# A transformer block: the second attention's keys and queries laid into row strips by DMA

**Profile.** How to read it: one execution, slowest core, us unless ns; L and a number is a source line. 1 busy time by engine, 2 the same in 40 slices (tenths; PEclk the granted TensorE clock), 3 DMA queues, 4 the chain that set the end, 5 groups by cost and what they waited for, 6 DMA issues and landing times. The chain is left out here.

```text
span 656.0 us, 18668 instructions
## 1 busy us (share of the span) xinstructions
PE 576.5 (88%) x5499; PEld 419.0 (64%) x5500; DVE 495.1 (75%) x1261; ACT 428.3 (65%) x897; POOL 322.1 (49%) x417
## 2 busy tenths in 40 slices
PE   2978999999999998889868999999679999996354
PEld 2547989989899896888854566666435555553102
DVE  3988777777777774276868777777788888884797
ACT  2865878778778788355545666666437777776244
POOL 3713777777767778455215777767551111113002
PEclk9989999999999999799969999999979999999555
DMA  9000000000000000600000000000000000000001
GB/s 222 6 1 2 3 2 0 0 0 0 0 0 0 0 0 2 226 9 1 1 1 17 18 17 18 18 18 18 9 1 3 1 1 1 1 2 1 0 1 64
DMA packets 11257, 11.26 MB, mean 17 GB/s; under 512 B 4299, under 2 KB 9942, under 8 KB 10806
## 3 DMA queue, kind: packets, MB, share of 16 engines
q1 hardware_dynamic: 11222, 10.83, 5.9%
HBM read 7.55 MB, written 1.05 MB: 13 GB/s over the span
## 5 line engine op out<-in xcount | busy, mean ns | idle before, releaser
L430 POOL TENSOR_TENSOR p_lo<-p,p_hi 128x512 f16<-128x512 f32 x128 | 147.8, 1157 | 78.9 <-ACT p L406 78.9
L404 ACT ACTIVATE p_hi<-bank 128x512 f16<-128x512 f32 x128 | 76.5, 597 | 39.7 <-PE bank L358 36.2
L1366 DVE TENSOR_REDUCE neg_max<-bank 128x2 f32<-128x512 f32 x128 | 84.7, 687 | 13.1 <-PE bank L1259 10.8
L1346 ACT ACTIVATE arena_v<-bank 128x512 f32<-128x512 f32 x128 | 76.0, 599 | 24.1 <-PE bank L1276 21.8
L449 DVE TENSOR_REDUCE neg_max<-bank 128x2 f32<-128x512 f32 x128 | 86.5, 679 | 0.5
L1192 POOL TENSOR_TENSOR mix<-mix,arena_v 128x256 f32<-128x256 f32 x96 | 70.1, 730 | 23.8 <-DVE arena_v L1145 18.9
L406 ACT ACTIVATE p<-bank 128x512 f32<-128x512 f32 x128 | 75.7, 591 | 0.0
L440 DVE TENSOR_TENSOR t_lo<-bank,t_hi 96x512 f16<-96x512 f32 x64 | 43.9, 686 | 39.3 <-ACT t_hi L412 39.2
L1073 ACT ACTIVATE arena_v<-bank 128x256 f32<-128x256 f32 x128 | 49.1, 384 | 37.0 <-DVE arena_v L1145 28.2
L356 PE MATMUL bank<-t_hi,ctx_halves 97*128 97x256 f16 x256 | 70.2, 274 | 2.0 <-ACT p L406 2.0
L357 PE MATMUL bank<-t_lo,ctx_halves 96*128 96x256 f16 x256 | 69.8, 273 | 0.0
(11 more groups left out here) (267 smaller groups left out, 1519.9 us busy)
## 6 DMA issues: line engine op xcount, KB each, us to landing
arena_v<-in_f_w SPq DMA_DIRECT2D x1, 2048.0 KB, 7.7
arena_o<-k_mix SPq DMA_DIRECT2D x64, 32.0 KB, 1.9
xres<-in_x SPq DMA_DIRECT2D x1, 1024.0 KB, 12.5
out<-xres SPq DMA_DIRECT2D x4, 256.0 KB, 2.1
arena_o<-in_ctx_t SPq DMA_DIRECT2D x1, 768.0 KB, 7.4
arena_v<-in_ctx_tok SPq DMA_DIRECT2D x1, 768.0 KB, 4.5
arena_o<-in_l_wq_t SPq DMA_DIRECT2D x1, 512.0 KB, 9.0
wo<-in_l_wo SPq DMA_DIRECT2D x1, 512.0 KB, 12.4
```

Source lines behind the costliest of these rows:

```text
L404: nc.scalar.activation(p_hi[:, s % RING, :], score_bank[r][:, :], ACT.Exp, scale=SCALE0)
L430: nc.gpsimd.tensor_tensor(p_lo[:, r, :], p32[:, s % 2, :], p_hi[:, r, :], ALU.subtract).then_inc(lo_ready, 1)
L1346: nc.scalar.activation(p1[:, s % RING1, :], score_bank[s % 2][:, :], ACT.Exp, scale=SCALE1).then_inc(p1_ready, 1)
L1366: nc.vector.tensor_reduce(neg_max1[:, g, QT * j:QT * j + QT], max_bank[s % 2][:, :].rearrange("p (q k) -> p q k", q=QT), AX.X, ALU.max, ne ...
```

**Timings so far.**

| what | before |
|---|---|
| time, median of 3 runs | 657.83 us |
| profiled execution, its own time | 657.81 us |
| span of the profile | 656.0 us |
| TensorE matmuls busy | 576.5 us (88%) |
| VectorE / ScalarE / GpSimd busy | 495.1 / 428.3 / 322.1 us |
| expert loop and its end (340.6 to 479.8 us on the profile's axis), GpSimd: the 96 later sums of the experts, mean; the 16 powers, mean | 730 ns; 550 ns |
| second attention, 480.5 to 590.0 us: busy TensorE / VectorE / ScalarE | 107.40 / 95.56 / 79.93 us |

**Reference program.**

```python
x = x + _L0_xattn_ref(_layernorm(x), ctx_768, ...)      # 16 heads of 64
x = x + _L0_ffn_ref(_layernorm(x), ...)                 # mixture of 8 experts, top 2
x = x + _L1_xattn_ref(_layernorm(x), ctx_768, ...)      # 16 heads of 8
x = x + _L1_ffn_ref(_layernorm(x), ...)                 # quantized gated layer

def _L1_xattn_ref(x, xf, q_w, q_b, k_w, k_b, v_w, v_b, ln_g, ln_b, tln_g, tln_b):
    B, T, D = x.shape
    N, H = xf.shape[1], 16
    dh = D // H
    xn = _layernorm(x, ln_g, ln_b)
    xfn = _layernorm(xf, tln_g, tln_b)
    q = (xn @ q_w + q_b).reshape(B, T, H, dh)
    k = (xfn @ k_w + k_b).reshape(B, N, H, dh)
    v = (xfn @ v_w + v_b).reshape(B, N, H, dh)
    att = jnp.einsum('bthd,bnhd->btnh', q, k) / np.float32(np.sqrt(dh))
    w = jax.nn.softmax(att, axis=2)
    return jnp.einsum('btnh,bnhd->bthd', w, v).reshape(B, T, D)
```

**Modification.** Keys are projected once for all tokens, at the end of the preparation stage, as four products of 512 columns into one bank, without slots, and split into two halves. Twelve transfers then lay the halves into the slots of a tile that GpSimd has filled with ones; the zeroed copies and ScalarE's zero writes are gone. Queries are projected once for every second token tile as one product of 256 columns, split, and laid into their slots by twelve transfers a sequence. In the second attention each product contracts over its head's 24 or 25 rows alone, in its strip of partitions, and the halves of a head's scores alternate with those of a later head's maxima, on another strip. TensorE's steps of that stage are written out instead of looped.

```diff
-        k_rows = sb2("k_rows", [C + 1, GT, 4, ROWS])
-        k_arr = sb2("k_arr", [C + 1, GT, 4 * ROWS])
-        q_rows = sb2("q_rows", [D, GT, 4, ROWS])
-
-
-        q_arr = sb2("q_arr", [D, GT, 4 * ROWS])
-        qb_rows = sb2("qb_rows", [1, GT, 4, ROWS])
+        k_rows = sb2("k_rows", [C + 1, 4, DH1, GT])
+        k_arr = sb2("k_arr", [C + 1, D])
+        q_rows = sb2("q_rows", [D, 4, DH1, GT])
+
+
+        q_arr = sb2("q_arr", [D, D])
+        qb_rows = sb2("qb_rows", [1, 4, DH1, GT])
+        k_hi, k_lo = ctx_hi, ctx_lo
+        k_place = arena_o[:, 0:GT * N // 2].bitcast(F16).rearrange("p (g n) -> p g n", g=GT)
...
+                sp.wait_ge(keys_ones, GT)
+                sp.wait_ge(k_lo_ready, NT // 4)
+                for j in range(4):
+                    for a, half in enumerate((k_hi, k_hi, k_lo)):
+                        sp.dma_start(k_place[ROWS * j + DH1 * a:ROWS * j + DH1 * a + DH1, :, :],
+                                     half[ROWS * j:ROWS * j + ROWS, :]).then_inc(k_placed, 16)
...
+                    if 0 <= i - K_AT < NT // 4:
+                        n = i - K_AT
+                        pe.wait_ge(v1_read, NT // 4)
+                        wait(pe, k_lo_ready, n)
+                        nc.tensor.matmul(side_bank[1][:, :], k_arr[:, :], zc_t[:, 512 * n:512 * n + 512], start=True,
+                                         stop=True).then_inc(k_done, 1)
...
+                    if 0 <= i - K_AT < NT // 4:
+                        n = i - K_AT
+                        act.wait_ge(k_done, n + 1)
+                        nc.scalar.activation(k_hi[:, 512 * n:512 * n + 512], side_bank[1][:, :],
+                                             ACT.Copy).then_inc(k_hi_ready, 1)
...
-                    if i in (3, 4, 5):
+                    if i == 3:
                         act.wait_ge(ld4, 160)
-                        act.wait_ge(rows_zero, 4)
-                        w = slice(DH1 * (i - 3), DH1 * (i - 3) + DH1)
                         for dst, src in ((k_rows, kw_ext), (q_rows, qw), (qb_rows, qb_row)):
-                            nc.scalar.activation(dst[:, :, :, w], src[:, :].rearrange("p (g j d) -> p g j d", g=GT, j=4),
+                            nc.scalar.activation(dst[:, :, :, :], src[:, :].rearrange("p (g j d) -> p j d g", g=GT, j=4),
...
+                    if 11 <= t < 11 + GT:
+                        pool.wait_ge(o_t_done, GT * N * 2 // (H0 * DH0 * 4))
+                        nc.gpsimd.memset(k_place[:, t - 11, :], 1.0).then_inc(keys_ones, 1)
...
+                    if 0 <= i - K_AT < NT // 4:
+                        n = i - K_AT
+                        dve.wait_ge(k_hi_ready, n + 1)
+                        nc.vector.tensor_tensor(k_lo[:, 512 * n:512 * n + 512], side_bank[1][:, :],
+                                                k_hi[:, 512 * n:512 * n + 512], ALU.subtract).then_inc(k_lo_ready, 1)
...
+        q_hi, q_lo = (arena_o[:, (GT + n) * N // 2:(GT + n + 1) * N // 2].bitcast(F16) for n in range(2))
...
-                        if has(k, r) and e == AT_KEYS:
-                            wait(pe, k_mixed, k * 2 + r)
-                            wait(pe, q_mixed, k * 2 + (r - LAG_Q))
-                            pair(kq_bank, k_arr, zc_t, k, r).then_inc(k_done, 1)
...
-                        if has(k, r - LAG_Q) and e == AT_QUERIES:
-                            if has(k, r):
-                                pe.wait_ge(k_mixed, k * 2 + (r + 1))
-                                wait(pe, q_mixed, k * 2 + (r - LAG_Q))
-                            pe.wait_ge(z2t_read, k * 2 + (r - 2 - r % 2))
-                            pair(q_bank(k, r), q_arr, z2_t, k, r - LAG_Q).then_inc(q_done, 1)
+                        if queries_at(k, r) and e == AT_QUERIES:
+                            wait(pe, q_lo_ready, k + (r - LAG_Q) // 2)
+                            pe.wait_ge(z2t_read, k * 2 + (r - 2))
+                            nc.tensor.matmul(q_bank[:, 0:S], q_arr[:, :], z2_t[:, query_tokens(k, r)], start=True,
+                                             stop=True).then_inc(q_done, 1)
...
-                        if has(k, r) and e == AT_ZERO:
-                            g = 2 * (r % 2)
-                            nc.scalar.activation(k_zeros[:, :, g:g + 2, bass.ds((k + r // 2) * (S // 2), S // 2)],
-                                                 zero[:, 0:1].unsqueeze(2).unsqueeze(3).to_broadcast([P, 4, 2, S // 2]),
-                                                 ACT.Copy).then_inc(k_zeroed, 1)
-                        if has(k, r) and e == AT_KEYS:
-                            act.wait_ge(k_done, k * 2 + (r + 1))
-                            wait(act, k_mixed, k * 2 + (r - 1))
-                            nc.scalar.activation(k_half[:, r % 2, :, :], kq_bank[:, :].rearrange("p (g n) -> p g n", g=2),
-                                                 ACT.Copy).then_inc(k_half_ready, 1)
...
+                        if queries_at(k, r) and e == AT_QUERIES:
+                            act.wait_ge(q_done, k + ((r - LAG_Q) // 2 + 1))
+                            nc.scalar.activation(q_hi[:, query_tokens(k, r)], q_bank[:, 0:S], ACT.Copy).then_inc(q_hi_ready, 1)
...
+                                act.wait_ge(k_placed, 192)
...
+                        if queries_at(k, r) and e == AT_QUERIES:
+                            dve.wait_ge(q_hi_ready, k + ((r - LAG_Q) // 2 + 1))
+                            nc.vector.tensor_tensor(q_lo[:, query_tokens(k, r)], q_bank[:, 0:S], q_hi[:, query_tokens(k, r)],
+                                                    ALU.subtract).then_inc(q_lo_ready, 1)
...
-                for placed in k_placed:
-                    sp.wait_ge(placed, 64 * NT // 2)
+                for b in range(B):
+                    tokens = slice(S * b, S * b + S)
+                    sp.wait_ge(q_lo_ready, b + 1)
+                    wait(sp, q_placed[b % 2], 192 * (b // 2))
+                    for j in range(4):
+                        for a, half in enumerate((q_hi, q_lo, q_hi)):
+                            sp.dma_start(q_mix[ROWS * j + DH1 * a:ROWS * j + DH1 * a + DH1, :, tokens],
+                                         half[ROWS * j:ROWS * j + ROWS, tokens]).then_inc(q_placed[b % 2], 16)
...
-                def maxima(b, s):
-                    g, j = (s // 4) % GT, s % 4
-                    wait(pe, max1_read, count(b, s) - 1)
-                    for q in range(QT):
-                        last = nc.tensor.matmul(max_bank[s % 2][:, S * q:S * q + S],
-                                                q_mix[:, g, bass.ds((b + s // H1) * S + P * q, P)],
-                                                k_mask[:, j, g, bass.ds((b + s // H1) * S, S)], start=True, stop=True)
-                    last.then_inc(max1_done, 1)
+                def maximum(s, q):
+                    g, at = (s // 4) % GT, s // H1 * S
+                    rows = slice(ROWS * (s % 4), ROWS * (s % 4) + SHIFT_ROW)
+                    if q == 0:
+                        if s % H1 == 0:
+                            pe.wait_ge(q_placed[s // H1 % 2], 192 * (s // (2 * H1) + 1))
+                        wait(pe, max1_read, s - 1)
+                    last = nc.tensor.matmul(max_bank[s % 2][:, S * q:S * q + S], q_mix[rows, g, at + P * q:at + P * q + P],
+                                            k_place[rows, g, at:at + S], start=True, stop=True)
+                    if q == QT - 1:
+                        last.then_inc(max1_done, 1)
...
-                def scores(b, s):
-                    g, j = (s // 4) % GT, s % 4
-                    if j == 0:
-                        pe.wait_ge(shift1_row[(s // 4) % 2], b * 32 + 16 * (s // 8 + 1))
-                    wait(pe, p1_ready, count(b, s) - 1)
-                    for k in range(QT):
-                        last = nc.tensor.matmul(score_bank[s % 2][:, S * k:S * k + S],
-                                                k_mask[:, j, g, bass.ds((b + s // H1) * S + P * k, P)],
-                                                q_mix[:, g, bass.ds((b + s // H1) * S, S)], start=True, stop=True)
-                    last.then_inc(scores1_done, 1)
+                def score(s, k):
+                    g, at = (s // 4) % GT, s // H1 * S
+                    rows = slice(ROWS * (s % 4), ROWS * (s % 4) + SHIFT_ROW + 1)
+                    if k == 0:
+                        if s % 4 == 0:
+                            pe.wait_ge(shift1_row[(s // 4) % 2], 16 * (s // 8 + 1))
+                        wait(pe, p1_ready, s - 1)
+                    last = nc.tensor.matmul(score_bank[s % 2][:, S * k:S * k + S], k_place[rows, g, at + P * k:at + P * k + P],
+                                            q_mix[rows, g, at:at + S], start=True, stop=True)
+                    if k == QT - 1:
+                        last.then_inc(scores1_done, 1)
...
+                pe.wait_ge(k_placed, 192)
 
                 def step(b, s):
```

(135 more changed lines are left out.)

3 lines of the change are left out of this document (removed).

**Outcome.** The kernel now needs 9.9% more time.

The changed kernel took 722.76 us, the kernel before 657.62 us (medians of 4 runs each; for the kernel before, a fourth run of 657.42 us has come to the three above): 1.0987 times as long, 95% interval 1.0955 to 1.102. The profiled execution's span is 721.1 us, 65.1 us more than before.

A forecast was written before the change was run, and what follows sets the result against it. TensorE was taken to bound the expert loop, VectorE to be the next limit in the second attention; -21.5 + 14 + 5 - 7 = -9.5 us gave about 648 us, range 637 to 659.

The forecast's parts named there:

- the way to the other side: Strips in the second attention don't overlap, key chain wholly at lower clock plus issues takes 20 us: about 661 us; slower 0.16.
- expert loop -21.5 us: Mixture-of-experts loop: key products gone (13.8 us), query products merged (7.7 us); GpSimd stays below TensorE's new 6.3 us a tile.
- the join ahead of it +14: Between preparation and expert loop: key chain some 10 us, twelve issues 7.3 us; loop starts about 14 us later.
- the join behind it +5: Between expert loop and second attention: twelve query issues add 7.3 us, shorter last product saves 2 to 3; about 5 lost.
- second attention -7: Second attention: products on different row strips overlap, so 7 us of VectorE's 13.1 us idle before its maxima goes.
- 10 + 7.3 - 2.5 - 2: Before the expert loop: key chain 10 us, twelve issues 7.3, less the old 2.5 us start delay and 2 us smaller preparation.

**Why the prediction was wrong.**

The forecast was 648 us and faster, with 661 us as the way to the other side; 722.76 us was measured. Its arithmetic named the right four places (expert loop -21.5 us, the join ahead of it +14, the join behind it +5, second attention -7) and missed the size in each, and in the largest also the sign.

**Main cause: the second attention lost TensorE's clock.** The forecast had the maxima and scores on strips of 24 and 25 rows overlap and so save 7 us of VectorE's waiting. They do overlap: products on two strips start 0.01 us apart. But the granted clock, 1.00 in that stage before, is 0.50 (1.2 GHz) after, up to the stage's last 3 us, and the stage takes 162.9 us instead of 122.0: 40.9 us of the 65.1 us. With these products put on strips in the kernel before, and TensorE's steps written out, the stage takes 163.3 us at a clock of 0.50 and the kernel 696.56 us against 659.16 us; its join, transfers and order of products were the old ones. The written-out steps are not the reason, since a kernel that has them too reached 1.00: in the changed kernel an added product of 512 columns ahead of each head's scores had the clock at 1.00 from about 547 us on, 40 us into the stage, when it contracted over all 128 partitions, and at 0.50 as long as there were strips when it contracted over 25 rows. Why the rise took 40 us stays open. And with the idle time ahead of the stage cut from 14.13 to 5.26 us the clock still was 0.50.

The step that failed is the -7 us for the second attention: if products on different strips overlap, TensorE is faster and VectorE waits less. The condition came true and the gain did not, because the forecast took the clock of the kernel before, 1.00, for products of another shape without a reason given; the lower clock came up only for the key chain. The overlap made up for half the clock and no more: two scores and two maxima take 0.54 us on strips and took 0.53 us before, while eight value products, which the change leaves as they are, take 1.08 us instead of 0.64. VectorE, whose 0.69 us maxima were to set the pace, worked 34.86 us of 40 before and about 25.9 us of 40 after.

The Trainium skill, in TensorE: Matmul & The Clock Gate, part 1, under What's actually happening, says that a gate sets the clock by how busy the engine has been. Taken as the profile's busy time this does not agree with the trace: stretches with 40.00 of 40.00 us busy are at 0.50, and here the measurement decides. The Trainium skill, in TensorEngine Tiling (Array Packing), under Key Properties, states that different tiles can execute in parallel. The trace agrees for tiles on different rows, by the two starts 0.01 us apart.

**The expert loop gave 4.4 us instead of 21.5.** The forecast took the keys' and queries' products out of a gapless TensorE, 0.86 us each, and held GpSimd harmless because seven sums of 0.73 us and a power of 0.55 us come to 5.7 us a tile. They are gone but for one query product of 0.43 us in two tiles, yet a tile takes 7.34 or 7.66 us instead of 7.68. The step that failed is that TensorE alone sets the pace: it now waits for GpSimd's sums and for the normalized tile that waits for GpSimd's power (between 380 and 470 us its weight loads wait 3.8 and 8.2 us for these). GpSimd cannot start a sum before VectorE has its term, for which it waits 18.0 us in that stretch, so its 5.7 us is a floor and not its pace. With six of its seven sums halved, 455 ns each instead of 729, the loop shrank from 120.1 to 111.9 us. That is a part; the rest of the 17 us that did not come stays open.

**The first join cost 18.5 us instead of 14.** The chain of four key products through one bank was put at 10 us and takes 13.8, since three of the four products run at the lower clock (2.03 us and more, against 1.13 us for the first), and twelve issues take 8.55 us, not 7.3. The forecast's own terms, 10 + 7.3 - 2.5 - 2, add up to 12.8 us and not to 14.

**The second join cost 10.1 us instead of 5.** The forecast had twelve issues of 0.61 us behind the last batch's queries. An issue takes 0.69 us, and the last two batches become ready 5.35 us apart, so 24 issues, not twelve, stand in a row ahead of the join, 0.74 us apart. With the key issues moved past the first join and the last batch's twelve past the second, the kernel took 708.21 us, 14.6 us less.

The sum as measured: 18.5 - 4.4 + 10.1 + 40.9 = 65.1 us. Open is how fast the strips would run at the full clock with nothing added: the only long stretch at 1.00 with strips has the added product ahead of every score, and VectorE worked 7.4 to 8.3 us of 10 there, somewhat less than the 8.7 us of the kernel before.

**What to carry to other kernels.**

Before products are cut down to a few rows, ask what the granted clock will do in that stage: here the overlap saved matmul time and half the clock took it back, 0.54 us against 0.53 us. Busy time does not show such a loss; the row of the clock does, and so does the distance between matmuls that were not changed. When work is taken off the engine that never waits, compute the next engine's pace with its waits and not from its busy time alone. Transfers issued ahead of a join cost their issue time there (8.55 us for twelve in this kernel), and issues of neighbouring batches add up.

**What the runs showed of the hardware that was not expected.**

With scores and maxima on strips of 24 and 25 rows the clock stayed at 0.50 from 504 to 663 us, in which the records show TensorE busy almost without a break. An added product of 512 columns a head changed that only when it covered all 128 partitions, after 40 us at 0.50; on 25 rows the clock stayed at 0.50 for 200 of the stage's 203 us. One SyncE issue took 0.67 us (128 KB) and 0.69 us (16 KB) in the new layouts against 0.61 us (32 KB) in the old one.
